# Dense output projection of an attention kernel, with the softmax sums sent through DRAM

**Profile.** The page is one execution under the profiler, slowest core; times in us unless marked ns, Lnnn a source line. Parts: engine busy times, 40 slices in busy tenths (PEclk is TensorE's granted clock), DMA queues, the critical chain, the costliest instruction groups (busy, mean ns, idle before and its releaser), DMA issues. The chain is left out here.

```text
span 1317.9 us, 29188 instructions
## 1 busy us (share of the span) xinstructions
PE 1184.6 (90%) x9266; PEld 677.4 (51%) x9267; DVE 872.5 (66%) x1493; ACT 718.7 (55%) x1585; POOL 296.7 (23%) x275
## 2 busy tenths in 40 slices
PE   3998987999999999999999999999998429999997
PEld 1655552443544544444534444444442318999997
DVE  7443327778768768768768867867861636666765
ACT  1554550767567567566566566666666514444443
POOL 5433330001202202202202202202202421111111
PEclk9999995999999999999999999999999659999999
DMA  3599951747438437437536635634401646666663
GB/s 128 218 296 261 353 233 53 129 68 125 70 62 142 73 54 123 98 54 120 101 53 109 113 53 105 117 53 96 76 2 57 232 157 229 237 227 230 224 232 112
DMA packets 85381, 180.36 MB, mean 137 GB/s; under 512 B 11534, under 2 KB 52177, under 8 KB 79058
## 3 DMA queue, kind: packets, MB, share of 16 engines
q1 hardware_dynamic: 81874, 171.24, 52.2%
q0 software_dynamic: 3456, 8.46, 1.8%
HBM read 91.36 MB, written 46.35 MB: 104 GB/s over the span
## 5 line engine op out<-in xcount | busy, mean ns | idle before, releaser
L683 DVE TENSOR_REDUCE nm<-psA 128x1 f32<-128x640 f32 (+3 forms) x512 | 510.8, 1017 | 156.5 <-PE psA L987 153.6
L943 ACT ACTIVATE wide<-psS 128x512 f32<-128x512 f32 (+1 forms) x896 | 451.3, 573 | 245.2 <-PE psS L1007 126.4
L1004 PE MATMUL psS<-W 104*128 104x512 bf16 (+3 forms) x1024 | 298.7, 347 | 25.0 <-ACT wide L943 23.8
L1016 PE MATMUL psO<-wide,W 128*32 128x512 f32 (+3 forms) x2048 | 229.3, 532 | 0.0
L1004 PEld LDWEIGHTS psS<-W 104*128 104x128 bf16 x1024 | 92.4, 98 | 241.3 <-ACT wide L943 183.3
L985 PE MATMUL psA<-W 96*128 96x512 bf16 x512 | 201.8, 394 | 12.2 <-PEq L178 7.5
L986 PE MATMUL psA<-W 96*128 96x128 bf16 (+3 forms) x512 | 157.3, 307 | 0.0
L1344 ACT ACTIVATE g<-fH,b1T 128x128 f32<-128x128 f32 x320 | 91.5, 369 | 117.7 <-PE fH L1433 112.3
L1433 PE MATMUL fH<-hh,wide 128*128 128x128 bf16 x1920 | 122.1, 221 | 5.0 <-DVE hh L1370 5.0
L1433 PEld LDWEIGHTS fH<-hh,wide 128*128 128x128 bf16 x1920 | 115.2, 99 | 7.4 <-issue 5.7
L987 PE MATMUL psA<-mask_q,identb 128*128 128x128 bf16 x512 | 115.1, 225 | 0.0
(11 more groups left out here) (167 smaller groups left out, 1384.2 us busy)
## 6 DMA issues: line engine op xcount, KB each, us to landing
wide<-W SPq DMA_DIRECT2D x40, 1024.0 KB
W<-qk_parts SPq DMA_DIRECT2D x192, 128.0 KB, 5.2
qk_parts<-part SPq DMA_DIRECT2D x16, 1152.0 KB, 5.4
v_quads<-vs SPq DMA_DIRECT2D x8, 2048.0 KB, 7.6
W<-v_quads SPq DMA_DIRECT2D x32, 512.0 KB, 6.9
W<-qk_parts SPq DMA_DIRECT2D x192, 64.0 KB, 4.6
stage<-in_L_ffn_w_dram SPq DMA_DIRECT2D x16, 512.0 KB, 7.6
wide<-in_L_ffn_w_dram SPq DMA_DIRECT2D x4, 2048.0 KB, 7.8
```

The costliest lines, as they stand in the source:

```text
L683: dve.tensor_reduce(nm[q % 2][:, i, h:h + 1], ps[:, 0:TM + (i + 1) * P], AX.X, ALU.max, negate=True).then_inc(row_read, 1)
L943: act.activation(pr[g % 2][:, h, 512 * k:512 * k + width(bank)], psS[cols_r.bank(kind, "exp", q, u, k)][:, 0:width(bank)], ACT.Exp).then_i ...
L1004: ins = pe.matmul(ps[:, at:at + nq], ks[q][0:SROWS + MROWS, h, kb * P:(kb + 1) * P], qs[q][0:SROWS + MROWS, h, q0:T], start=True, stop=not ...
L1016: ins = pe.matmul(psO[32 * h:32 * h + 32, q0:T], vq[q][:, kb, h, :], pr[g % 2][:, h, at:at + T - q0], start=kb == 0, stop=kb == KB - 1)
```

**Timings so far.**

| what | before |
| --- | --- |
| median time of 3 launches | 1319.89 us (1318.75 to 1320.24) |
| the profiled execution: time, span | 1319.6 us, 1317.9 us |
| TensorE (PE) busy | 1184.6 us, 90% of the span |
| VectorE (DVE) / ScalarE (ACT) / GpSimd (POOL) busy | 872.5 / 718.7 / 296.7 us |
| output projection, all matmuls (line 1026) | 64.8 us busy, 256 records |
| a row fetch for the experts, 130 KB, issue to landing | 2.0 us median |

**Computes.**

```python
def xattn(x, mem):                      # x is layer-normalised, mem is the context
    q = x @ Wq
    k, v = split(concat(mem, x) @ Wkv)
    dots = q_heads @ k_heads.T * 16 ** -0.5      # masked: key j > i + 512
    out = softmax(dots) @ v_heads                # 16 heads of 16
    return merge(out) @ Wout + bout

def ffn(h):                             # h is layer-normalised
    logits = (h @ w_red) @ normalised(wg).T
    idx, score = argmax(softmax(logits)), max(softmax(logits))
    y = gelu(h @ w1[idx] + b1[idx]) @ w2[idx] + b2[idx]
    return y * score

x = x + tanh(g_xattn) * xattn(layernorm(x), ctx)
x = x + tanh(g_ffn) * ffn(layernorm(x))
```

**Change tried.** The results and the sums of each step are copied from PSUM into one of two buffers as before, and from there eight small transfers per step put the values of the heads densely into two tiles of 128 partitions and the sums into a DRAM tensor. The sums come back as one tile of 128 partitions by 64, VectorE takes the reciprocal of that, the result is stored in DRAM, and 16 transfers spread it, each to 16 partitions. GpSimd then multiplies two tiles instead of four and adds the bias of the projection to the residual rows; its additions of the sums and VectorE's shuffles and its reciprocals on 128 by 512 are gone. The output projection takes two products per block of tokens. Its four blocks move from sixteenths 2, 4, 6 and 8 of the second step to 10, 12 and 14 and the first sixteenth of the third step; the pieces behind it move back too, up to the last scatter indices from (3, 7) to (3, 14). At the end, the transfers of the sums stand in SyncE's queue ahead of the loads of the experts' weights.

```diff
-        TAIL_ROW = {(1, 2): 0, (1, 4): 1, (1, 6): 2, (1, 8): 3, (2, 13): 7, (3, 5): 8}
-        TAIL_COL = {(2, 6): 4, (2, 8): 5, (2, 10): 6}
+        TAIL_ROW = {(1, 10): 0, (1, 12): 1, (1, 14): 2, (2, 0): 3, (3, 4): 7, (3, 12): 8}
+        TAIL_COL = {(2, 12): 4, (2, 14): 5, (3, 1): 6}
...
+                def repack(n, q):
+                    sp.wait_ge(o_out, n + 1)
+                    for h in range(HQ):
+                        o, r = 64 * (q % 2) + DH * h, raw[q % 2]
+                        sp.dma_start(pk[q // 2][o:o + DH, :], r[32 * h:32 * h + DH, :]).then_inc(pk_in[q % 2], 16)
+                        sp.dma_start(sums_d[HQ * q + h:HQ * q + h + 1, :], r[32 * h + DH:32 * h + DH + 1, :]).then_inc(pk_in[q % 2], 16)
+
+                def collect(tb):
+                    for p in range(2):
+                        sp.wait_ge(pk_in[p], 2 * PK * (tb + 1))
+                    sp.dma_start(lc[:], sums_d.rearrange("h (c n) -> (h c) n", c=CH)).then_inc(l_in, 16)
+
+                def spread(tb):
+                    sp.wait_ge(l_inv, tb + 1)
+                    sp.dma_start(inv_d.rearrange("h (c n) -> (h c) n", c=CH), li[:]).then_inc(l_st, 16)
+                    sp.wait_ge(l_st, 16 * (tb + 1))
+                    for k in range(KC):
+                        for h in range(P // DH):
+                            o = P // DH * k + h
+                            sp.dma_start(hT[DH * h:DH * (h + 1), k, :], inv_d[o:o + 1, :].to_broadcast([DH, T])).then_inc(r_in, 16)
...
                 sp.wait_ge(pv_done, 4 * B * QUADS)
                 sp.wait_ge(row_out, 16 * NB * (B - 1))
+                repack(B * QUADS - 1, QUADS - 1)
+                collect(B - 1)
+                spread(B - 1)
                 for w in range(4):
                     if w >= 2:
                         sp.wait_ge(w1_lo[w - 2], 1)
...
-                    for q in range(QUADS):
-                        pool.wait_ge(r_out, QUADS * tb + q + 1)
-                        pool.tensor_tensor(ot[q][:], raw[q][:], hT[:, q % 2, :], ALU.mult).then_inc(ot_done, 1)
+                    pool.wait_ge(x_in, 16 * (tb + 1))
+                    pool.tensor_tensor(xres[:], xres[:], c["boutb"][:].unsqueeze(1).to_broadcast([P, NB, D]), ALU.add).then_inc(xb_done, 1)
+                    pool.wait_ge(r_in, 16 * (P // DH) * KC * (tb + 1))
+                    for k in range(KC):
+                        pool.tensor_tensor(ot[k][:], pk[k][:], hT[:, k, :], ALU.mult).then_inc(ot_done, 1)
...
-                    pe.wait_ge(ot_done, QUADS * tb + QUADS)
+                    pe.wait_ge(ot_done, KC * tb + KC)
                     wait(pe, row_read, rows_r.reused(b, kind, name, n))
                     ps = psA[rows_r.bank(kind, name, n)]
-                    for q in range(QUADS):
-                        ins = pe.matmul(ps[:, 0:D], ot[q][:, n * P:(n + 1) * P], c["wout"][:, q, :], start=q == 0, stop=q == QUADS - 1)
+                    for k in range(KC):
+                        ins = pe.matmul(ps[:, 0:D], ot[k][:, n * P:(n + 1) * P], c["wout"][:, k, :], start=k == 0, stop=k == KC - 1)
                     ins.then_inc(row_done, 1)
```

More of the change, by code:

```diff
@@ L20 @@
 HQ = HEADS // QUADS
-SN = DH // QUADS
+CH = 8
+PK = 16 * 2 * HQ
 NB = T // P
@@ L228, in _ @@
                 for p in range(2):
-                    pool.memset(vs[p][:], 0.0).then_inc(ones_set, 1)
-                    pool.wait_ge(ones_set, (1 + QUADS) * p + 1)
-                    for q in range(QUADS):
-                        pool.memset(vs[p][:, q, :, :, DH + SN * q:DH + SN * (q + 1)], 1.0).then_inc(ones_set, 1)
-                        pool.wait_ge(ones_set, (1 + QUADS) * p + q + 2)
+                    pool.memset(vs[p][:], 1.0).then_inc(ones_set, 1)
                     if p == 0:
@@ L333, in body @@
                     if isinstance(i, int) and i == 0:
-                        act.wait_ge(ones_set, (1 + QUADS) * (p + 1))
+                        act.wait_ge(ones_set, p + 1)
                     wait(act, v_st[p], 16 * i)
@@ L413, in low_w1, with attend @@
     return eng.tensor_tensor(lo, t, hi, ALU.subtract)
-def attend(nc, c, ar, x, w1, b1, w2, parts_d, v_d, rows_d):
+def attend(nc, c, ar, x, w1, b1, w2, parts_d, v_d, sums_d, inv_d, rows_d):
     N_M = 2
@@ L436, in attend @@
         mT = [sb(f"mT{p}", [MROWS, T], BF16) for p in range(2)]
-        osb = sb("osb", [P, T], F32)
-        lsum = sb("lsum", [P, T], F32)
-        ot = [sb(f"ot{q}", [P, T], F32) for q in range(QUADS)]
+        raw = [sb(f"raw{p}", [P, T], F32) for p in range(2)]
+        pk = [sb(f"pk{k}", [P, T], F32) for k in range(KC)]
+        ot = [sb(f"ot{k}", [P, T], F32) for k in range(KC)]
+        lc = sb("lc", [P, T // CH], F32)
+        li = sb("li", [P, T // CH], F32)
         xres = sb("xres", [P, NB, D], F32)
@@ L470, in attend @@
         skip = sb("skip", [1, E], F32)
-        ge, gs = (a[0:1, 0:TILES * E].rearrange("p (t e) -> p t e", e=E) for a in (lsum, osb))
-        b1n = osb[0:E * FC, 0:P]
+        ge, gs = (a[0:1, 0:TILES * E].rearrange("p (t e) -> p t e", e=E) for a in raw)
+        b1n = raw[1][0:E * FC, 0:P]
         te = sb("te", [1, TILES], F32)
@@ L490, in attend @@
         shift_made, shift_in = sem("shift_made"), sem("shift_in")
-        o_out, l_out, l_inv, r_out, ot_done = (sem(n) for n in ("o_out", "l_out", "l_inv", "r_out", "ot_done"))
-        raw = [osb] + ot[1:]
+        pk_in = [sem(f"pk_in{p}") for p in range(2)]
+        o_out, l_inv, r_in, ot_done, xb_done = (sem(n) for n in ("o_out", "l_inv", "r_in", "ot_done", "xb_done"))
+        l_in, l_st = sem("l_in"), sem("l_st")
         x_in = sem("xres_in")
@@ L587, in body @@
                             load_v(sp, ar, v_d, bn, qn)
+                        if q == 1 and not first:
+                            sp.wait_ge(ot_done, KC * b)
+                        if not (first and q == 0):
+                            repack(n - 1, (q - 1) % QUADS)
+                        if q == 0 and not first:
+                            collect(b - 1)
                         if q == 3:
@@ L598, in body @@
                             send_shift((q + 1) % QUADS, cols_r.count(b, kind, "shift", q))
+                        if q == 0 and not first:
+                            spread(b - 1)
                 iterate(sp, body)
@@ L623, in rstd @@
                     pool.tensor_tensor(rs[:], ve[:], c["mhalf"][:, 0:NB], ALU.pow).then_inc(rstd_done, 1)
[L625 to L630, removed]
-                def divide(tb):
-                    for q in range(QUADS):
-                        pool.wait_ge(r_out, QUADS * tb + q + 1)
-                        pool.tensor_tensor(ot[q][:], raw[q][:], hT[:, q % 2, :], ALU.mult).then_inc(ot_done, 1)
+                def divide(tb):
+                    pool.wait_ge(x_in, 16 * (tb + 1))
[3 more added lines that the diff above has]
+                        pool.tensor_tensor(ot[k][:], pk[k][:], hT[:, k, :], ALU.mult).then_inc(ot_done, 1)
                 def scatter(tb):
@@ L647, in body @@
                         n = b * QUADS + q
-                        if q >= 2:
-                            gather(b, q - 1)
                         if q == 0 and not first:
-                            gather(b - 1, QUADS - 1)
                             divide(b - 1)
@@ L662, in body @@
                             pool.tensor_tensor(v[:, :, 1, :], t, v[:, :, 0, :], ALU.subtract).then_inc(w2_lo, 1)
-                        if q == 1 and not first:
+                        if q == 2 and not first:
                             rstd(b - 1)
@@ L670, in _ @@
                 iterate(pool, body)
-                gather(B - 1, QUADS - 1)
                 divide(B - 1)
@@ L691, in shift, with inverse_sums @@
                     dve.tensor_tensor(mp[:, :, 1, :], nm[q % 2][:], mp[:, :, 0, :], ALU.subtract).then_inc(shift_made, 1)
[L693 to L708, removed]
+                def inverse_sums(tb):
+                    dve.wait_ge(l_in, 16 * (tb + 1))
+                    dve.reciprocal(li[:], lc[:]).then_inc(l_inv, 1)
                 dve.memset(ones[:], 1.0)
@@ L729, in x1 @@
                         if n == 0:
-                            dve.wait_ge(x_in, 16 * tb + 16)
+                            dve.wait_ge(xb_done, tb + 1)
                         dve.wait_ge(row_done, rows_r.count(b, kind, name, n))
@@ L819, in tail @@
                             score, ranks, slot_sum, slot_ints]
-                TAIL_DVE = ((1, 2), (1, 4), (1, 6), (1, 8), (1, 9), (1, 9), (1, 10), (1, 11), (1, 12), (1, 13), (1, 15), (2, 13),
-                            (2, 14), (2, 15), (3, 0), (3, 1), (3, 2), (3, 3), (3, 4), (3, 5), (3, 6), (3, 7))
-                SUMS = {4: 0, 5: 1, 7: 2, 8: 3, 10: 4, 11: 5, 13: 6, 14: 7}
+                TAIL_DVE = ((1, 10), (1, 12), (1, 14), (2, 0), (2, 1), (2, 1), (2, 2), (2, 3), (2, 4), (2, 5), (2, 7), (3, 4),
+                            (3, 5), (3, 6), (3, 7), (3, 8), (3, 9), (3, 10), (3, 11), (3, 12), (3, 13), (3, 14))
```

(36 more changed lines are left out.)

**After the run.** The edit saved 1.6% of the run time.

The changed kernel takes 1297.98 us (median of 4, 1296.7 to 1300.4); the kernel before took 1319.87 us beside it (1318.75 to 1320.24). The ratio is 0.984, with a 95% interval of 0.982 to 0.986.

The account below looks back on a forecast made before the run. The prediction took TensorE to set the loop's pace. From 1319.9 us it took 23 for halved products, added 19 for the later end and took 1 for a shorter setup: 1315 us, range 1304 to 1327 us.

Parts of the forecast that it names:

- Halved products: Output projection in the loop: half its products go, 3.9 us a batch, seven times, 27 us; 23 us taken.
- new waits for ScalarE: Loop: some of the 27 us turns into TensorE waiting for ScalarE's exponentials, which follow closely, leaving 23 us.
- The sum: Whole kernel: 1319.9 - 23 (loop) + 19 (end) - 1 (shorter setup) = 1315 us.
- TensorE sets the pace within the loop: Loop: TensorE busy 110.34 of 115 us of a batch, VectorE 85.05, ScalarE 70.45.
- Off the path: Loop: work that VectorE and GpSimd lose gains no time; sums over DRAM arrive well before the second step's tenth sixteenth.
- The end: Behind the loop: first weight load waits about 20 us for the sums' transfers, the norm moves with it; 19 us counted.
- The other side: Slower case: ScalarE's pace holds TensorE, half of 27 us comes back, end loses 20: 1326 us; chance of slower 0.24.

**Why the prediction was right or wrong.**

**The main cause.** Two things shorten the loop over the batches by 42.0 us. Half of the output projection's products are gone: with the products done twice in the changed kernel, the loop is 24.1 us longer and the whole kernel takes 1322.81 us, not 1297.98. And the norm on ScalarE, with what follows it, stands where it costs TensorE nothing: 17.8 us of the loop's gain remain with the products as many as before. The end behind the loop gives back 22.9 us, and the setup is 1.8 us shorter.

**Halved products: right in size, in part by luck.** The forecast took 27 us from the busy time of the projection (31.3 us in four batches, half of it seven times) and 4 off for new waits for ScalarE, so 23. Measured are 24.1 us. But no new waits for ScalarE came. The busy time itself fell to 17.5 us in four batches and not to half, 3.45 a batch and not 3.9.

**The move of the pieces: the step that failed.** The sum had no term for it, and 17.8 us are about the whole distance from the forecast of 1315 us to the 1297.98 measured: the other errors nearly cancel (24.1 and not 23 us won in the products, 22.9 and not 19 lost at the end, 1.8 and not 1 won in the setup). The forecast said that TensorE sets the pace within the loop, which is true as an average (110 of 115 us busy; these 115 us were read as a batch, but a batch took 100.0 or 101.6 us), and expected new waits for ScalarE, where the change removed old ones. A batch has four steps, each in sixteen sixteenths. In the first quarter of a step ScalarE works on without a pause; there the norm, at the third and fourth sixteenth, held TensorE up for 1.33 and 1.01 us, and in every second batch eight matmuls behind it took 1.94 us instead of 1.07, at a mean granted clock of 0.60 over 4 us. At the tenth and eleventh sixteenth it is free: with only the norm and its followers moved there in the kernel before, the stretch of a batch with the norm (from the twelfth sixteenth of the second step to that of the third) fell from 26.3 or 27.9 to 21.6 us, the length of one with no pieces at all; about 2.9 us of this went to later stretches with the followers, so some 18 us in seven batches are an estimate of what the move is worth, close to the 17.8. With the norm put back into a first quarter in the changed kernel, waits of 1.32 and 1.01 us and the 0.60 returned, and it took 1328.66 us, though a part of that is due to pieces which had to be packed behind it. The view of the waits had it before the change: 12.2 us of waits for ScalarE in four batches, the longest 1.3 us.

**"Off the path": half right.** The forecast called what VectorE and GpSimd lose off the path. Where those pieces stood before, that is so: the stretch with the reciprocals took 21.6 us, as long as one without pieces. It also said that the sums come back from DRAM in time, and so they do: TensorE has no wait for GpSimd's products within the loop. But the old pieces could not have stayed where they were. With the pieces of the tail moved and the sums still on the chip, GpSimd waited 7 us for its late scatter to land before it added the sums, VectorE and TensorE waited behind it, and the kernel took 1358.56 us. With VectorE's reciprocals and shuffles of the sums set later too, its row maxima came late for TensorE (2.2 us of waits a batch), and the kernel took 1320.14 us, the time of before. So the 17.8 us belong to the move and the sums over DRAM together. That no on-chip schedule could have had them isn't shown; two were tried.

**The end: right in kind, 4 us short.** The forecast said that the load of the experts' weights waits for the transfers of the softmax sums and takes the norm of the last batch with it, 19 us. Its own terms add up to 22 and not to the 20 that it wrote: 12 for the issues, 8 for four landings, 2 for the scatter that is waited for first. The first load moved by 21.0 us, the norm by 21.2, and all behind the loop by 22.9. The issues took 12.0 us as forecast, and the whole way from the first of them to the load 16.1 us, so landings and the reciprocal cost 4.1 and not 8. Ahead of them 4.9 us passed, 0.6 for the last copy and the rest until the scatter had landed, and not 2. So the sum came near because two errors offset each other. Loads of weights ahead of the sums don't win this back: with two of the four loads issued first, the small transfers landed behind the 4 MB, their last issue was followed by the fetch after 10.2 us instead of 1.4, and the kernel took 1294.04 us, which the ratios don't tell apart from 1297.98.

**The other side.** Slower was to come if ScalarE's pace held TensorE. It didn't: the waits for ScalarE fell from 12.2 to 6.0 us in four batches.

**What to carry to other kernels.**

An engine that is busy 96% of the time on average can still stand at single places, and a piece that is put between the work of others costs by where it stands: look for the longest single wait of the pacing engine, see which piece of the helping engine lies in front of it, and compare the stretch with one that has no pieces. When a change moves pieces and removes work at once, give each a term of its own in the sum. And a piece that is set later holds up whatever waits for its last transfer, so follow what comes after it on its engine before moving it.

**What the runs showed of the hardware.**

Behind two waits of 1.33 and 1.01 us, 0.6 us of work apart, TensorE's granted clock fell to the lower level for a time in every second batch; the mean of the 4 us behind was 0.60 and the batch was 1.5 us longer. In three batches between them the waits were the same and the clock stayed at 1.00; in the last batch, which directly follows one with a fall, it fell again. With the norm put back into a first quarter in the changed kernel, two such waits left the clock at 1.00 in the first two of seven batches, and it fell behind them in each of the other five.

The last of the four scatters landed within about 1.6 us at the end of the kernel after (from 976.25 plus 0.96 to 978.84), but held GpSimd for 7.1 us at the start of a step in the kernel with only the norm moved, and for 7.3 us at the start of a step in the kernel after itself. In the kernel with only the norm moved, 12 loads of queries and keys, the values and a weight load had been issued from 627.85 to 635.04 us, and 285 GB/s were moved from 637.00 to 641.60 us, while GpSimd waited; that this traffic is the reason is likely, but not shown.
